# Macaron block with a routed expert layer: normalising shared with VectorE, logits tile by tile, new order of units, scatters in pairs

## The diff under test

Normalising of a tile (four groups of 128 tokens, one instruction each) is divided in NM and NR2: ScalarE does the first two groups, VectorE the last two, each with a semaphore of its own; NR stays with ScalarE. The logits of a tile are formed right after that tile's transposed copy instead of all 16 groups at the end. The scatters come in 16 groups of two per half instead of 8 of four, over the same slots. The units, the tiles' loads of routed outputs (GL) and some routing steps stand at other slots.

```diff
@@ -31,7 +31,8 @@
 
 
 ON_DEMAND = {(1, 1)}
-GROUP = 4
+GROUP = 2
+BY_DVE = {"NM": 2, "NR": 0, "NR2": 2}
 MOM_T = 2
 GROUPS = 2 * HALF_S // GROUP
 SHB = HALF_S // 2
@@ -52,15 +53,14 @@
 
 def main_order():
 
-    parts = [("S", 0, 0, 0, 7, 0), ("S", 0, 1, 0, 1, 0), ("S", 0, 0, 7, 8, 0), ("S", 0, 1, 1, 3, 0),
-             ("R", 0, 0, 0, 4, 0), ("S", 0, 1, 3, 4, 0), ("R", 0, 0, 4, 23, 0), ("R", 0, 1, 0, 6, 0),
-             ("S", 0, 1, 4, 5, 0), ("R", 0, 1, 6, 8, 0), ("S", 0, 1, 5, 6, 0), ("R", 0, 1, 8, 11, 0),
-             ("S", 0, 1, 6, 7, 0), ("R", 0, 1, 11, 19, 0), ("S", 0, 1, 7, 8, 0), ("R", 0, 1, 19, 23, 0),
-             ("S", 1, 0, 0, 8, 12), ("R", 1, 0, 0, 2, 4), ("R", 1, 0, 2, 23, 2), ("R", 1, 1, 0, 2, 0),
-             ("S", 1, 1, 0, 1, 0), ("R", 1, 1, 2, 5, 0), ("S", 1, 1, 1, 2, 0), ("R", 1, 1, 5, 8, 0),
-             ("S", 1, 1, 2, 3, 0), ("R", 1, 1, 8, 10, 0), ("S", 1, 1, 3, 4, 0), ("R", 1, 1, 10, 11, 0),
-             ("S", 1, 1, 4, 5, 0), ("R", 1, 1, 11, 13, 0), ("S", 1, 1, 5, 6, 0), ("R", 1, 1, 13, 20, 0),
-             ("S", 1, 1, 6, 7, 0), ("R", 1, 1, 20, 23, 0), ("S", 1, 1, 7, 8, 0)]
+    parts = [("S", 0, 0, 0, 7, 0), ("S", 0, 1, 0, 3, 0), ("S", 0, 0, 7, 8, 0), ("R", 0, 0, 0, 7, 0),
+             ("S", 0, 1, 3, 4, 0), ("R", 0, 0, 7, 23, 0), ("R", 0, 1, 0, 6, 0), ("S", 0, 1, 4, 5, 0),
+             ("R", 0, 1, 6, 8, 0), ("S", 0, 1, 5, 6, 0), ("R", 0, 1, 8, 18, 0), ("S", 0, 1, 6, 7, 0),
+             ("R", 0, 1, 18, 19, 0), ("S", 0, 1, 7, 8, 0), ("R", 0, 1, 19, 23, 0), ("S", 1, 0, 0, 8, 12),
+             ("R", 1, 0, 0, 4, 4), ("R", 1, 0, 4, 23, 2), ("R", 1, 1, 0, 2, 0), ("S", 1, 1, 0, 1, 0),
+             ("R", 1, 1, 2, 3, 0), ("S", 1, 1, 1, 2, 0), ("R", 1, 1, 3, 8, 0), ("S", 1, 1, 2, 3, 0),
+             ("R", 1, 1, 8, 13, 0), ("S", 1, 1, 3, 4, 0), ("R", 1, 1, 13, 15, 0), ("S", 1, 1, 4, 6, 0),
+             ("R", 1, 1, 15, 23, 0), ("S", 1, 1, 6, 8, 0)]
     units, r, at, tick = [], 0, 0, {}
     for kind, f, h, lo, hi, pause in parts:
         at += pause
@@ -110,21 +110,22 @@
             put(s + 7, "PT", f, k)
             put(s + 7, "PTC", f, k)
         put(at + 4, "CH", 3 * f, h)
-        put(at + 12, "GT", f, h)
+        for t in range(HALF_T):
+            put(at + 1 * t + 8, *(("GU", f, h, t) if t else ("GT", f, h)))
         put(at + 12, "R1", f, h)
-        put(at + 12, "TW", f, h)
-        put(at + 14, "CN", f, h)
-        put(at + 14, "R2", f, h)
+        put(at + 13, "TW", f, h)
+        put(at + 15, "CN", f, h)
+        put(at + 15, "R2", f, h)
         for n, name in enumerate(("LE", "IM", "IV", "IW")):
-            put({(0, 0): (-10, 5, 13, 17), (0, 1): (21, 25, 31, 34), (1, 0): (138, 145, 148, 154), (1, 1): (196, 191, 195, 195)}[f, h][n], name, f, h)
+            put({(0, 0): (-10, 5, 11, 15), (0, 1): (22, 26, 35, 36), (1, 0): (141, 145, 149, 155), (1, 1): (198, 193, 197, 197)}[f, h][n], name, f, h)
         if (f, h) not in ON_DEMAND:
             for g in range(GROUPS):
-                put({(0, 0): 2 + g * 2 // 1, (0, 1): 23 + g * 5 // 2, (1, 0): 141 + g * 1 // 1}[f, h], "SC", f, h, g)
+                put({(0, 0): 2 + g * 2 // 2, (0, 1): 23 + g * 5 // 4, (1, 0): 141 + g * 1 // 2}[f, h], "SC", f, h, g)
 
     def mix(h, at):
         for t in range(HALF_T):
             k, s = HALF_T * h + t, at[t]
-            put(s - 1, "GL", 0, k)
+            put(s - 5, "GL", 0, k)
             put(s + 0, "CB", 0, k)
             put(s + 1, "ST", 1, k)
             if (t + 1) % MOM_T == 0:
@@ -170,24 +171,24 @@
             put(s + 5, "FF2", k)
             put(s + 5, "XD", k)
 
-    prepare(0, 0, -33)
+    prepare(0, 0, -34)
     prepare(0, 1, 5)
-    for b, s in enumerate([56, 58, 60]):
+    for b, s in enumerate([53, 55, 57]):
         put(s, "WT", b)
     for l in range(1, NSQ):
-        put(60 + 3 * l, "PW", l)
+        put(57 + 3 * l, "PW", l)
     mix(0, [77, 78, 82, 83])
     scan(0, 96)
     gate(0, 109)
     feed(0, 119)
     prepare(1, 0, 123)
     mix(1, [133, 133, 138, 139])
-    scan(1, 152)
+    scan(1, 153)
     gate(1, 163)
     feed(1, 171)
     prepare(1, 1, 175)
-    for t, s in enumerate([216, 218, 220, 223]):
-        put(s - 1, "GL", 1, t)
+    for t, s in enumerate([215, 221, 222, 227]):
+        put(s - 5, "GL", 1, t)
         put(s, "CB", 1, t)
         put(s + 2, "OUT", t)
     return aux
@@ -442,6 +443,9 @@
         s_cb0 = sem("first_choice_added")
         s_cb = sem("combined")
         s_nr = sem("nrm_ready")
+        s_nmv = sem("half_normalised_by_vector")
+        s_nrv = sem("nrm_ready_by_vector")
+        s_nr2v = sem("nrm2_ready_by_vector")
         s_vv = sem("v_ready")
         s_cv = sem("conv_ready")
         s_th = sem("conv_tanh_ready")
...
                     pool.wait_ge(s_zf[h], 16)
                     pool.wait_ge(s_nm, NB * f + HALF_T * (h + 1))
+                    if BY_DVE["NM"]:
+                        pool.wait_ge(s_nmv, NB * f + HALF_T * (h + 1))
...
@@ -735,8 +745,8 @@
                     if c % 2:
                         ins.then_inc(free("UP", u.m, c // 2), 1)
 
-            def normalise(dst, src, k, which, done):
-                for s in range(SUB):
+            def normalise(step, dst, src, k, which, done):
+                for s in range(SUB - BY_DVE[step]):
                     i = SUB * k + s
                     ins = nc.scalar.activation(dst(s), src[:, i, :], ACT.Identity, scale=rst[:, which, i:i + 1],
                                                bias=nmr[:, which, i:i + 1])
@@ -757,7 +767,7 @@
                 elif name == "NM":
                     f, k = key
                     act.wait_ge(s_mom, MOMENTS[3 * f, k // HALF_T])
-                    normalise(lambda s: XN[:, SUB * k + s, :], x_tok, k, 0, s_nm)
+                    normalise("NM", lambda s: XN[:, SUB * k + s, :], x_tok, k, 0, s_nm)
                 elif name == "NR":
                     k = key[0]
                     act.wait_ge(s_mom, MOMENTS[1, k // MOM_T])
...
-                    normalise(lambda s: XN[:, SUB * k + s, :], x_tok, k, 1, s_nr)
+                    normalise("NR", lambda s: XN[:, SUB * k + s, :], x_tok, k, 1, s_nr)
                 elif name == "NR2":
                     k = key[0]
                     act.wait_ge(s_mom, MOMENTS[2, k // HALF_T])
                     if k >= 2:
                         filled(act, "T2", k - 2, 0)
-                    normalise(lambda s: nrm2[:, k % 2, s, :], XN, k, 0, s_nr2)
+                    normalise("NR2", lambda s: nrm2[:, k % 2, s, :], XN, k, 0, s_nr2)
                 elif name == "UE":
                     k = key[0]
                     t = k % HALF_T
@@ -921,6 +931,12 @@
                     link(TT(ratio[:, 0, r], ve[:, 1, r], rst[:, 1, r], ALU.mult))
                     count(TT(ratio[:, 1, r], ratio[:, 0, r], rst[:, 0, r], ALU.mult))
 
+            def normalise(step, dst, src, k, which, done):
+                for s in range(SUB - BY_DVE[step], SUB):
+                    i = SUB * k + s
+                    ins = TS(dst(s), src[:, i, :], rst[:, which, i:i + 1], nmr[:, which, i:i + 1], ALU.mult, ALU.add)
+                ins.then_inc(done, 1)
+
             ex3 = lambda a: a.unsqueeze(2).to_broadcast([P, HALF_S, E])
             tok3 = lambda a: a.unsqueeze(1).to_broadcast([P, HALF_S, E])
 
@@ -1074,6 +1090,24 @@
                         moments(slice(SUB * MOM_T * at, SUB * MOM_T * (at + 1)), True)
                     else:
                         moments(slice(HALF_S * at, HALF_S * (at + 1)), False)
+                elif name == "NM" and BY_DVE["NM"]:
+                    f, k = key
+                    dve.wait_ge(s_mom, MOMENTS[3 * f, k // HALF_T])
+                    normalise("NM", lambda s: XN[:, SUB * k + s, :], x_tok, k, 0, s_nmv)
+                elif name == "NR" and BY_DVE["NR"]:
+                    k = key[0]
+                    dve.wait_ge(s_mom, MOMENTS[1, k // MOM_T])
+                    if (0, k // HALF_T) in ON_DEMAND:
+                        dve.wait_ge(s_xn[k // HALF_T], 16 * HALF_T)
+                    else:
+                        dve.wait_ge(s_sc[k // HALF_T], 16 * 2 * HALF_S)
+                    normalise("NR", lambda s: XN[:, SUB * k + s, :], x_tok, k, 1, s_nrv)
+                elif name == "NR2" and BY_DVE["NR2"]:
+                    k = key[0]
+                    dve.wait_ge(s_mom, MOMENTS[2, k // HALF_T])
+                    if k >= 2:
+                        filled(dve, "T2", k - 2, 0)
+                    normalise("NR2", lambda s: nrm2[:, k % 2, s, :], XN, k, 0, s_nr2v)
                 elif name == "R1":
...
@@ -1199,6 +1233,15 @@
                     ins = TR(bank(name, *key, 0)[:, s * P:(s + 1) * P], src(s), ident[:])
                 ins.then_inc(full(name, *key, 0), 1)
 
+            def logits(f, h, t):
+                emptied(pe, "PT", f, HALF_T * h + t, 0)
+                for s in range(SUB * t, SUB * (t + 1)):
+                    i = HALF_S * h + s
```

(25 more changed lines are left out.)

## The computation

```python
def _L0_ffn_ref(x, gate_w, gate_b, w1, b1, w2, b2, ws1, bs1, ws2, bs2):   # 8 experts, 2 per token, 512 hidden
    logits = xf @ gate_w + gate_b
    top_w, top_i = jax.lax.top_k(logits, K)
    gw = jax.nn.softmax(top_w, axis=-1)
    combine = (gw[:, :, None] * jax.nn.one_hot(top_i, E)).sum(axis=1)
    for e in range(E):
        h = jax.nn.gelu(xf @ w1[e] + b1[e], approximate=False)
        out = out + combine[:, e:e + 1] * (h @ w2[e] + b2[e])
    shared = jax.nn.gelu(xf @ ws1 + bs1, approximate=False) @ ws2 + bs2
    return out + shared

x = x + 0.5 * _L0_ffn_ref(_layernorm(x), ...)
h = layernorm(_layernorm(x)) ; v = silu(h @ v1) ; xc = silu(conv3(h @ w1)) ; y = ssm(xc, A, B, C)
a = (y * v) @ w2 + _layernorm(x) ; a = a + gelu(layernorm(a) @ ff1) @ ff2 ; x = x + a
x = x + 0.5 * _L0_ffn_ref(_layernorm(x), ...)
```

## The kernel as it stood

| | before |
|---|---|
| median of 3 runs | 679.43 us (676.58 to 679.63) |
| profiled execution, its own time | 678.51 us |
| its span in the profile | 676.8 us |
| PE busy | 580.3 us, 86% |
| ACT, DVE, POOL busy | 327.8, 289.6, 310.3 us |
| mean granted clock of PE | 0.924 |

### One profiled run, no edit

How to read it: one execution, slowest core, us unless ns; L and a number is a source line. 1 busy time by engine, 2 the same in 40 slices (tenths; PEclk the granted TensorE clock), 3 DMA queues, 4 the chain that set the end, 5 groups by cost and what they waited for, 6 DMA issues and landing times.

```text
span 676.8 us, 12666 instructions
## 1 busy us (share of the span) xinstructions
PE 580.3 (86%) x3707; PEld 502.3 (74%) x3707; DVE 289.6 (43%) x938; ACT 327.8 (48%) x835; POOL 310.3 (46%) x331
## 2 busy tenths in 40 slices
PE   1596999959999899999859697999999699999980
PEld 0496989949997668867647474768788679899980
DVE  3385374001139642234567994244342821421115
ACT  3154454524756863307445453326664355545540
POOL 3147747777535422412102785114223267777750
PEclk9997899989999899959956799889998899999995
DMA  8961153434564112300040212213133133662416
GB/s 289 359 184 48 51 174 120 152 109 135 180 205 154 47 55 71 106 10 32 13 124 1 97 36 74 91 55 126 58 105 113 65 122 101 205 193 84 145 40 186
DMA packets 75329, 76.43 MB, mean 113 GB/s; under 512 B 9440, under 2 KB 56784, under 8 KB 75264
## 3 DMA queue, kind: packets, MB, share of 16 engines
q1 hardware_dynamic: 65592, 56.51, 26.0%
q0 software_dynamic: 9312, 19.09, 8.6%
q10 hardware_dynamic: 360, 0.03, 0.0%
HBM read 26.71 MB, written 24.77 MB: 76 GB/s over the span
## 4 chain that ended last, share of the span: by engine, by line
PE 52%; POOL 15%; DVE 14%; issue 8%; DMA 6%; ACT 3%; SPq 1%; DVEq 0%; ACTq 0%; POOLq 0%
PE Z L1191 18%; PE Z L1176 16%; POOL sorted_x_dram L673 11%; DVE x_tok L1048 3%; PE Z L1220 3%; DMA G<-token_y_dram 2%; POOL token_y_dram L682 2%; PE Z L1335 2%; PE Z L1326 2%; ACT XN L741 2%; PE Z L1314 2%; PE Z L1158 2%; PE Z L1199 2%; PE Z L1297 2%; PE Z L1312 2%
## 5 line engine op out<-in xcount | busy, mean ns | idle before, releaser
L682 POOL DMA_INDIRECT token_y_dram<-yo,destI x156 | 151.8, 973 | 215.8 <-DVE yo L885 180.4
L1191 PEld LDWEIGHTS Z<-W,hf 128*128 128x128 f32 x1760 | 218.3, 197 | 26.7 <-issue 20.3
L1191 PE MATMUL Z<-W,hf 128*128 (+1 forms) x1760 | 224.8, 281 | 13.5 <-DVE yo L885 9.8
L733 ACT ACTIVATE hf<-Z,colv 128x256 f32<-128x256 f32 (+1 forms) x496 | 189.4, 450 | 75.0 <-PE Z L1176 71.1
L1176 PE MATMUL Z<-xb,w1r 128*128 128x256 f32 (+1 forms) x736 | 156.0, 356 | 0.3 <-ACT xb L717 0.3
L1176 PEld LDWEIGHTS Z<-xb,w1r 128*128 128x128 f32 x736 | 123.5, 197 | 12.3 <-issue 0.8
L673 POOL DMA_INDIRECT sorted_x_dram<-XN,posI x96 | 102.8, 1071 | 50.1 <-issue 31.3
L885 DVE TENSOR_TENSOR yo<-Z,b2bc 128x256 f32<-128x256 f32 (+1 forms) x92 | 35.1, 383 | 203.5 <-PE Z L1191 155.8
L717 ACT ACTIVATE xb<-Z 128x256 f32<-128x256 f32 (+1 forms) x92 | 32.1, 351 | 142.0 <-PE Z L1158 141.4
L1176 PE MATMUL Z<-xfT,W 128*128 128x256 f32 x256 | 69.3, 421 | 6.4 <-DVE x_tok L892 6.4
L1176 PEld LDWEIGHTS Z<-xfT,W 128*128 128x128 f32 x256 | 52.3, 214 | 14.8 <-issue 7.5
(11 more groups left out here) (178 smaller groups left out, 506.2 us busy)
## 6 DMA issues: line engine op xcount, KB each, us to landing
w1r<-W SPq DMA_DIRECT2D x92, 256.0 KB
G<-token_y_dram SPq DMA_DIRECT2D x32, 256.0 KB, 3.5
xin<-sorted_x_dram SPq DMA_DIRECT2D x48, 128.0 KB, 2.6
sorted_x_dram<-gel SPq DMA_DIRECT2D x2, 2496.0 KB, 12.7
W<-in_L_ffn_w_dram SPq DMA_DIRECT2D x16, 256.0 KB, 5.9
token_y_dram<-yo,destI POOLq DMA_INDIRECT x156
x_tok<-in_L_attn_x_dram SPq DMA_DIRECT2D x8, 256.0 KB, 5.6
out_dram<-x_tok SPq DMA_DIRECT2D x8, 256.0 KB, 2.8
```

What stands on the lines that cost most here:

```text
L682: pool.indirect_dma_start(yt_dram[u.h][:, :], bass.IndirectOffsetOnAxis(destI[:, u.h, u.block + s:u.block + s + 1], 0), yo[:, u.r % NY, s, ...
L733: ins = nc.scalar.activation(hf[:, u.m % NH, c, 0:u.w], bank("UP", u.m, c // 2)[:, o:o + u.w], ACT.Gelu, bias=bias)
L1191: ins = MM(bank("DN", u.m, 0)[:, s * P:(s + 1) * P], hf[:, u.m % NH, c, s * P:(s + 1) * P], W[:, e, 1, c * P:(c + 1) * P], start=c == 0, s ...
```

## Timing with the edit

New time over old: 0.9668, so faster.

| | before | after |
|---|---|---|
| median | 679.72 us (676.58 to 683.53, 10 runs) | 658.10 us (652.11 to 660.25, 10 runs) |
| ratio | | 0.9668, 95% interval 0.9633 to 0.9703 |
| profiled execution / its span | 678.51 / 676.8 us | 658.84 / 657.1 us |
| PE busy, PE idle in the span | 580.3, 96.5 us | 573.5, 83.6 us |
| ACT, DVE, POOL busy | 327.8, 289.6, 310.3 us | 311.5, 300.9, 310.7 us |

The account below looks back on a forecast made before the run. The prediction took the kernel to be held twice by a chain TensorE cannot cover: normalise, transpose, logits, routing, indirect writes. Terms 4 + 4 + 1, about 9 us off 679.4, gave 670.5 us; range 663 to 678.

Parts of the forecast that it names:

- 0.5 for the second layer normalisation: Second layer normalisation: VectorE's help may give 0.5 us; earlier loads of gathered rows may cost as much on SP's queue.
- The first preparation, 4 us earlier: Start of the kernel: halved ScalarE share and logits behind each tile's copy end the logits near 24.2, about 4 us earlier.
- GpSimd carries the gain on, to the first routed unit and until 147 us: After the first preparation: GpSimd's indirect DMAs, one after the other until about 147 us, carry the 4 us gain on.
- The second preparation again 4: Second preparation: same form, 6.98 us of logits, then GpSimd's writes up to the landing at 419.5; again 4 us.
- Groups of two change nothing: Scatters in groups of two: neither the number of writes nor, much, their pace changes; nothing by themselves.
- The end, 1 us: Kernel end: two shared units, not one, follow the routed ones, about 3.5 us each; GpSimd nearly saturated, so 1 us.
- The strongest way to the other side: New order against saturated GpSimd and more VectorE work opens TensorE gaps that eat all gains: 683 us; slower 0.08.

## Afterwards

### Why the prediction was wrong

It named the right stages and the right direction, and missed the size: 658.1 us against 670.5 with a low end of 663. The main cause of the measured 21.6 us is that two parts of the change are worth about 12 us each. With the preparation changed alone (normalising shared with VectorE, logits tile by tile) the kernel takes 665.8 us (0.9825 of before, interval 0.9763 to 0.9888); with the order alone (units, loads and combines at their new slots, scatters in pairs) 668.5 us (0.9822, 0.9740 to 0.9904). The prediction gave the first 8 (and 0.5 for the second layer normalisation), the second 1. In the profiled executions, 19.7 us apart, 12.9 us are less idle time of TensorE and 6.6 us less time lost to its half clock.

- "The first preparation, 4 us earlier": right in mechanism, a little small. The choice begins at 23.2 instead of 28.1 us, 4.9 earlier. ScalarE no longer sets the pace; two of four tiles' logits stand between the transposes and a third beside the last copy. The estimate took TensorE's transposes at the 1.13 us of a late group and all logits together at 7.0; they took 0.95 to 0.99 a group and 6.5.
- "GpSimd carries the gain on, to the first routed unit and until 147 us": right for the first routed unit (rows transposed 83.9 instead of 88.8 us). The stages up to the first combine keep their lengths, 60.7 and 60.7, 109.0 and 108.7 us. Between 85 and 125 us, though, the chain of waits now goes over TensorE's units and only then over GpSimd, whose part of it ends at 144.2 us instead of 146.9.
- "The second preparation again 4": 4.9 us between the last feed-forward matmuls and the choice, 22.9 and 18.0, and nothing of it is lost in the stage of scatters behind it, 64.5 and 64.4.
- "Groups of two change nothing": with groups of four put back into the changed kernel it took 658.7 us beside 658.1. The number of indirect DMAs and GpSimd's pace of 1.26 us are the same.
- "The end, 1 us", the only term for the new order: this term was mis-sized. The whole order gave about 12 us. The order of the last half, its unit list and the slots of its loads and combines, put alone into the kernel before, gave 4.6 us (675.1, ratio 0.9933, 0.9898 to 0.9969, so 2.1 to 6.9 us). Behind the last routed unit's output TensorE then idled 17.0 us instead of 19.2, and in the last half 2.6 instead of 3.3; where the rest of the 4.6 us comes from is not shown. The unit that moved behind the last routed one is only a part: alone it gave 1.7 us with an interval that touches zero. A unit's first product stays ahead of the routed one and only its second, 1.79 us, moves. GpSimd was as full as assumed (30.6 us busy of each 40 in either kernel), but did not give the gain back.
- The step that was missing altogether: TensorE's clock. The sum took durations from the rows as they stood and counted only waits that go away. In the trace TensorE works 69.2 us at half clock before and 56.1 after, which is 6.6 us of time. Most of that lies in the attention part of half 0, which the prediction did not mention: 136.5 us before, 130.7 after, with hardly a changed instruction. A stretch of it, before and then after (us, length, busy us of PE (x), PEld, DVE, ACT, POOL, granted clock, DMA share, GB/s):

```profile
274.00:302.50 28.50, 28.50 (x148) 21.00 (x147) 9.99 (x26) 5.11 (x16) 7.68 (x9) 0.80 0.20 66
```

```profile
274.00:302.50 28.50, 28.50 (x181) 23.07 (x180) 14.60 (x58) 9.33 (x29) 6.39 (x8) 0.94 0.13 45
```

TensorE is busy all through in both, yet does 148 instructions in one and 181 in the other, at a granted clock of 0.80 and 0.94. With the preparation alone it did 196, at 1.00:

```profile
274.00:302.50 28.50, 28.50 (x196) 23.25 (x196) 14.71 (x58) 10.54 (x34) 9.23 (x10) 1.00 0.18 63
```

In the attention part of half 0 TensorE worked 17.1 us at half clock before, 6.8 after, 6.8 with the order alone, 3.4 with the preparation alone, and 13.7 in the changed kernel with groups of four. If half of it is taken off, the stage is 127.9, 127.3, 128.8, 127.1 and 127.0 us. So of the 5.8 us that this stage gained 5.1 are the clock; the 0.5 us forecast for the second layer normalisation is too small to be told apart in it. Which edit decides how long the fall lasts is not settled. It follows none of the parts singly, and it varies where nothing changed: three further kernels, equal to the kernel before up to there, had 10.2, 13.7 and 17.1 us of such work.

In the preparations the clock can be tied to a cause. The second one, before:

```profile
336.22:338.67 2.45, 0.01 (x1) 0.00 (x0) 2.27 (x11) 0.00 (x0) 0.86 (x1) 1.00 0.09 30
338.67:357.18 18.51, 11.46 (x49) 9.89 (x50) 10.68 (x55) 8.30 (x20) 0.00 (x0) 0.50 0.39 114
```

TensorE waits 6.4 us for the first normalised tile. Within this wait it is granted half its speed, 1.2 GHz, and the 32 logits on the chain then take 7.0 us. With idle transposes put into that wait, the clock stayed full for the transposes, the logits took 4.2 us, and the kernel about 6 us less (674.2, ratio 0.9908, 0.9870 to 0.9946). The Trainium skill, "TensorE: Matmul & The Clock Gate", section "What's actually happening", says that the clock gate is set by how busy TensorE has been recently, half rate being the default and activity releasing it; the trace agrees in the preparation, with full clock after the filled wait and half after the empty one. The same page, "Terms", puts the penalty at the throttled time times one half; by that the 102.6 us of half clock in the span before would be an estimated 51 us, and the trace gives 34.6, half of the 69.2 us in which TensorE had work. The measurement decides.

The strongest way to the other side that was named, gaps from a fuller VectorE, did not come: VectorE's busy time rose by 11.3 us and PE's idle time fell.

### What to carry to other kernels

Split a span into full-speed work, idle time and half of the work done at half clock; if a change shortens waits ahead of TensorE, count the slower matmuls behind those waits too. A duration in a row is good for another kernel only at the clock of that row. And where a unit's second product lags behind by two units, moving a unit past another moves only part of it.

### What the runs showed of the hardware

- The granted clock fell to half in the attention part although TensorE showed no idle time ahead of it. The first row below has it busy throughout for 14.9 us, at full clock; from 287.90 us on its work there is two matmuls whose operands lie on a single partition (L1312), eight of 128x128 (L1314), and two of L1312 again. The second row is the fall, 13.7 us at 0.50. What of that work brought it about was not tried.

```profile
276.00:290.88 14.88, 14.88 (x96) 11.31 (x94) 3.88 (x7) 4.53 (x14) 5.74 (x6) 1.00 0.25 86
290.88:304.53 13.65, 13.65 (x45) 9.83 (x45) 5.49 (x19) 1.53 (x5) 1.92 (x2) 0.50 0.03 11
```

- The speed of the matmuls changes where the clock's record does: the eight of L1314 take 1.16 us from 288.95 us on, and 2.08 from 291.25.

```profile
288.95 1.16 PE L1314 MATMUL Z<-wT,gm 128*128 128x128 f32 x8
290.04 1.28 PE L1312 MATMUL Z<-bw,ones 1*128 1x512 f32 x2
291.25 2.08 PE L1314 MATMUL Z<-wT,gm 128*128 128x128 f32 x8
```

- Ahead of the first record of the clock the profile shows 1.00, and that is not what the matmuls had: the 32 logits of the kernel before take 6.97 us at 21 us, where 1.00 is shown, and 6.96 us at 350 us, where 0.50 is.
- Executions of one kernel with a lower granted clock tend to be longer: of the changed kernel's twelve, the one with a mean of 0.953 had a span of 650.3 us, the one with 0.935 a span of 658.2. The clock is not all of it, as spans of 653.7 and 658.5 us both stood at 0.943.
